# A reordered preparation of weights, with 26 matrix products whose result nobody reads

**Profiler page.** How to read it: one execution, slowest core, us unless ns; L and a number is a source line. 1 busy time by engine, 2 the same in 40 slices (tenths; PEclk the granted TensorE clock), 3 DMA queues, 4 the chain that set the end, 5 groups by cost and what they waited for, 6 DMA issues and landing times.

```text
span 953.3 us, 21294 instructions; the slowest of 8 cores (934.0 to 953.3 us)
## 1 busy us (share of the span) xinstructions
PE 890.5 (93%) x7892; PEld 566.6 (59%) x7892; DVE 754.1 (79%) x985; ACT 349.9 (37%) x411; POOL 279.3 (29%) x326
## 2 busy tenths in 40 slices
PE   0789779899999999999999999999999999999887
PEld 0567336565664757575757575666666665657653
DVE  4878778978586787979797969697979787858783
ACT  3656536252332334342424243433333333313220
POOL 0224422051231324142423232323323232302121
PEclk9989798878888999999999999999999999999999
DMA  8864636342434738373737464555454545232432
GB/s 257 272 171 105 170 67 139 85 89 45 106 73 89 134 67 156 67 155 46 166 57 138 86 136 84 126 88 123 90 121 97 117 91 125 53 89 46 116 62 89
DMA packets 213942, 104.74 MB, mean 110 GB/s; under 512 B 201169, under 2 KB 201297, under 8 KB 212817
## 3 DMA queue, kind: packets, MB, share of 16 engines
q1 hardware_dynamic: 213840, 103.37, 49.4%
q10 hardware_dynamic: 2, 0.02, 0.0%
HBM read 36.26 MB, written 16.78 MB: 56 GB/s over the span
## 4 chain that ended last, share of the span: by engine, by line
PE 77%; DVE 9%; issue 5%; DMA 3%; ACT 3%; POOL 2%; DVEq 0%; ACTq 0%; SPq 0%; POOLq 0%
PE ps_D L493 42%; PE ps_D L520 22%; PE ps_P L537 4%; PE ps_O L581 3%; PE ps_O L570 3%; PE ps_S L552 2%; DMA wst<-wf 2%; PE ps_D L503 1%; DVE bnst L964 1%; PE ps_all L605 1%; PE ps_all L607 1%; DVE R L995 1%; DMA R<-x 1%; DVE fold L1045 1%; ACT nb L729 1%
## 5 line engine op out<-in xcount | busy, mean ns | idle before, releaser
L493 PE MATMUL ps_D<-wMX,pT 128*128 128x512 f16 x1000 | 245.8, 390 | 3.0 <-DMA pT<-tk 2.1
L493 PE MATMUL ps_D<-wMY,pT 128*128 128x512 f16 x1000 | 244.2, 388 | 0.0
L400 POOL TENSOR_TENSOR R<-R,sbias 128x1024 f32<-128x1024 f32 x64 | 156.5, 2447 | 279.7 <-DVE sp L1019 135.7
L493 PEld LDWEIGHTS ps_D<-wMY,pT 128*128 128x128 f16 x1000 | 99.7, 100 | 124.2 <-issue 25.5
L493 PEld LDWEIGHTS ps_D<-wMX,pT 128*128 128x128 f16 x1000 | 93.5, 100 | 114.1 <-issue 25.7
L520 PE MATMUL ps_D<-qT,wQX 128*128 128x256 f16 x1024 | 139.4, 281 | 11.4 <-ACT wQX L846 6.6
L520 PE MATMUL ps_D<-qT,wQY 128*128 128x256 f16 x1024 | 138.8, 281 | 0.0
L964 DVE BATCH_NORM_STATS2 bnst<-R 128x6 f32<-128x512 f32 x192 | 123.9, 679 | 3.6 <-DMA R<-x 0.5
L995 DVE SCALAR_TENSOR_TENSOR R<-ps_D,scal,R 128x512 f32<-128x512 f32 x128 | 94.8, 741 | 36.9 <-PE ps_D L493 34.1
L761 ACT ACTIVATE sp<-sc 128x1024 f16<-128x1024 f32 x64 | 67.7, 1057 | 147.0 <-DVE sc L1011 147.0
L988 DVE SCALAR_TENSOR_TENSOR tk<-tk,nb 128x1024 f16<-128x1024 f16 x64 | 80.0, 1250 | 49.0 <-ACT tk L744 49.0
(11 more groups left out here) (87 smaller groups left out, 897.2 us busy)
## 6 DMA issues: line engine op xcount, KB each, us to landing
R<-x SPq DMA_DIRECT2D x32, 512.0 KB, 6.5
out<-R SPq DMA_DIRECT2D x31, 512.0 KB, 2.9
wst<-wf SPq DMA_DIRECT2D x8, 1024.0 KB, 20.4
wqA<-wq SPq DMA_DIRECT2D x12, 512.0 KB, 8.1
tst<-tab SPq DMA_DIRECT2D x2, 1024.0 KB, 17.8
wqB<-wq SPq DMA_DIRECT2D x4, 512.0 KB, 6.3
pT<-tk SPq DMA_TRANSPOSE x64, 4.4
sbias<-bias SPq DMA_DIRECT2D x1, 512.0 KB, 14.7
```

What stands on the lines that cost most here:

```text
L400: gp.tensor_tensor(r[:, :], r[:, :], sbias[:, :], op=ALU.add).then_inc(m_b[k], 1)
L493: last = pe.matmul(out[:, :], t[:, 1024 * v + 128 * kb:1024 * v + 128 * kb + 128], w[:, 1024 * kb + 512 * h:1024 * kb + 512 * (h + 1)], st ...
```

**Starting point.**

| | before |
|---|---|
| median of 3 runs | 954.35 us (953.81 to 954.9) |
| the profiled execution's own time | 954.7 us |
| span of the profiled (slowest) core, 5 | 953.3 us |
| spans of cores 0 to 5 | 951.1 to 953.3 us |
| spans of cores 6 and 7 | 934.0 and 935.1 us |
| TensorE / VectorE / ScalarE / GpSimd busy on core 5 | 93% / 79% / 37% / 29% |
| chain that ended last | TensorE 77%, VectorE 9%, issue 5% |

**Reference program.**

```python
def _ffn(x, w_freq_real, w_freq_imag, bias):
    w = jax.lax.complex(w_freq_real, w_freq_imag)      # [1024, 1024]
    y_freq = jnp.einsum('bnd,do->bno', jnp.fft.fft(x, axis=-1), w)
    return jnp.real(jnp.fft.ifft(y_freq, axis=-1)) + bias

def _attn(x, queries_weight):                          # 16 heads of 64
    q = heads(x @ queries_weight); k = heads(x); v = heads(x)
    return merge(jnp.tril(q @ k.T) @ v)                # no softmax

x = x + 0.5 * _ffn(_layernorm(x), w_freq_real, w_freq_imag, bias)
x = x + _attn(_layernorm(x), queries_weight)
x = x + 0.5 * _ffn(_layernorm(x), w_freq_real, w_freq_imag, bias)
```

**Change tried.** The steps of the preparation change places on every engine: folding and its differences are split for the first quarter of the spectrum, whose extra row is loaded into a buffer of its own and copied; ScalarE takes the transforms' first results ahead of the squares and all first-half query planes ahead of their scaling; VectorE takes `ve_rest` and the norms of kind 2 in another order. TensorE begins the FFN of groups 0 and 1, now all four halves, after two of the four weight steps, and the fourth half goes to a bank of ps_P. In the first pair, norms and planes of groups 2 and 3 move forward, and the statistics of groups 6 and 7 are computed by ScalarE as sums and sums of squares. TensorE issues 12, 6 and 8 products of 128x128 by 128x512 that nobody reads: before the last weight step of groups 0 and 1, before the first query of pair 0, and after the second query of pair 1.

```diff
+        def mv_count(k, g):
+            return g - 1 if k == 1 and g >= 8 else g + 1
...
                                  op1=ALU.mult).then_inc(m_nr, 1)
+
+        def gp_negmean(gp, g):
+            c = g - 6
+            gp.wait_ge(m_as, c + 1)
+            gp.tensor_scalar(negm[:, c:c + 1], asum[:, c:c + 1], -1.0 / D, None,
+                             op0=ALU.mult).then_inc(m_nm6, 1)
+
+        def gp_rstd_sums(gp, g):
+            c = g - 6
+            gp.wait_ge(m_aq, c + 1)
+            gp.wait_ge(m_n[1], g - 1)
+            r2 = rstd[1][g % 2]
+            gp.tensor_scalar(r2[:, 0:1], asq[:, c:c + 1], 1.0 / D, EPS, op0=ALU.mult,
+                             op1=ALU.add).then_inc(m_var, 1)
+            gp.wait_ge(m_var, c + 1)
+            gp.tensor_tensor(r2[:, 1:2], r2[:, 0:1], sexp[:, 0:1], op=ALU.pow).then_inc(m_rs[1], 1)
+            gp.wait_ge(m_rs[1], g + 1)
+            gp.wait_ge(m_nm6, c + 1)
+            gp.tensor_tensor(nmr[g % 2][:, :], negm[:, c:c + 1], r2[:, 1:2],
+                             op=ALU.mult).then_inc(m_nr, 1)
 
         def gp_bias(gp, k, g):
...
-                gp.wait_ge(m_fd, t + 1)
+                gp.wait_ge(m_fd, t + 2)
                 gp.tensor_scalar(w[:, 0:1], w[:, 2048:2049], 1.0, None,
...
             gp_rstd(gp, 2, 0)
             gp_rstd(gp, 2, 1)
-            gp_bias(gp, 1, 3)
             gp_rstd(gp, 1, 4)
             gp_rstd(gp, 1, 5)
             for P in range(NP - 1):
                 a, b, am, bm = 2 * P, 2 * P + 1, 2 * P - 2, 2 * P - 1
                 a2, b2, a4, b4 = 2 * P + 2, 2 * P + 3, 2 * P + 4, 2 * P + 5
                 a6, b6 = 2 * P + 6, 2 * P + 7
-                if P < NP - 2:
+                if P == 0:
+                    gp_rstd(gp, 2, a2)
                     gp.wait_ge(m_pv[1], b4 + 1)
                     gp_bias(gp, 1, a4)
-                    if P:
-                        gp.wait_ge(m_pv[3], bm + 1)
+                    gp_rstd(gp, 2, b2)
+                    gp.wait_ge(m_sb, s_index(b, 0) + 1)
+                    gp_bias(gp, 1, b4)
+                elif P < NP - 2:
+                    gp.wait_ge(m_pv[1], b4 + 1)
+                    gp_bias(gp, 1, a4)
+                    gp.wait_ge(m_pv[3], bm + 1)
                     gp_bias(gp, 1, b4)
                 if P:
                     gp.wait_ge(m_sb, s_index(a, 0) + 1)
                     gp_bias(gp, 3, am)
-                gp_rstd(gp, 2, a2)
-                gp_rstd(gp, 2, b2)
+                    gp_rstd(gp, 2, a2)
+                    gp_rstd(gp, 2, b2)
                 if P:
                     gp.wait_ge(m_sb, s_index(a, 1) + 1)
                     gp_bias(gp, 3, bm)
-                if P < NP - 3:
+                if P == 0:
+                    gp_negmean(gp, a6)
+                    gp_negmean(gp, b6)
+                    gp_rstd_sums(gp, a6)
+                    gp_rstd_sums(gp, b6)
+                elif P < NP - 3:
                     gp_rstd(gp, 1, a6)
                     gp_rstd(gp, 1, b6)
                 gp_rstd(gp, 3, a)
...
 
+        def unit_bank(item):
+            return ps_P[:, 0:512] if item == ("f", 1, 1, 1) else ps_D[UPOS[item] % 3]
...
                     pe.wait_ge(m_e[x], 2 * y + z + 1)
-            return ps_D[n % 3]
...
+        def pe_unread(pe, out, count):
+            for i in range(count):
+                pe.matmul(out, wMX[:, 128 * (i % 4):128 * (i % 4) + 128], wMX[:, 0:512],
+                          start=True, stop=True, skip_group_check=True)
+
         def pe_ffn_part(pe, g, h, kbs, first, final):
             t = turned(1, g)
-            out = ps_D[UPOS["f", 1, g, h] % 3]
+            out = unit_bank(("f", 1, g, h))
             for v, w in ((0, wMX), (1, wMY)):
                 for kb in kbs:
                     last = pe.matmul(out[:, :], t[:, 1024 * v + 128 * kb:1024 * v + 128 * kb + 128],
...
+            else:
+                pe.wait_ge(m_e[1], 4)
             for v, q in ((0, qX), (1, qY)):
                 for p in range(4 * w, 4 * w + 4):
...
-            for g, h in ((0, 0), (0, 1), (1, 0)):
+            pe.wait_ge(m_mx, 4)
+            pe.wait_ge(m_my, 4)
+            for g in range(2):
                 pe.wait_ge(m_t[1, g], 16)
-                pe.wait_ge(m_mx, 6)
-                pe.wait_ge(m_my, 6)
-                pe_ffn_part(pe, g, h, (0, 4, 1, 5, 2, 6), True, False)
+                for h in range(2):
+                    pe_ffn_part(pe, g, h, (0, 4, 1, 5), True, False)
+            pe.wait_ge(m_mx, 6)
+            pe.wait_ge(m_my, 6)
+            for g in range(2):
+                for h in range(2):
+                    pe_ffn_part(pe, g, h, (2, 6), False, False)
+            pe.wait_ge(m_vt, 8)
+            pe_unread(pe, ps_P[:, 512:1024], 12)
             pe.wait_ge(m_mx, 8)
             pe.wait_ge(m_my, 8)
-            for g, h in ((0, 0), (0, 1), (1, 0)):
-                pe_ffn_part(pe, g, h, (3, 7), False, True)
-            pe_ffn(pe, 1, 1, 1)
-            pe.wait_ge(m_vt, 8)
+            for g in range(2):
+                for h in range(2):
+                    pe_ffn_part(pe, g, h, (3, 7), False, True)
             for g in range(2, 4):
                 for h in range(2):
                     pe_ffn(pe, 1, g, h)
@@ -661,9 +723,13 @@
                 if P:
                     pe_state(pe, a)
                 else:
+                    pe_unread(pe, ps_P[:, 512:1024], 6)
                     pe.wait_ge(m_qw, 2)
                 pe_query(pe, P, 0)
                 pe_query(pe, P, 1)
+                if P == 1:
+                    pe.wait_ge(m_ma, 4)
+                    pe_unread(pe, ps_P[:, 0:512], 8)
                 pe_state(pe, b)
                 if P == 0:
...
 
+        def sc_sum(se, g):
+            n = NPOS[1, g]
+            se.wait_ge(m_dx[g % NSLOT], 16)
+            k2, g2 = NORMS[n - 2]
+            se.wait_ge(m_pv[k2], g2 + 1)
+            se.activation(nb[n % 2][:, :], R[g % NSLOT][:, :], AF.Copy,
+                          accum_out=asum[:, g - 6:g - 5]).then_inc(m_as, 1)
+
+        def sc_sum_squares(se, g):
+            n = NPOS[1, g]
+            se.wait_ge(m_nm6, g - 5)
+            se.wait_ge(m_as, g - 5)
+            se.activation(nb[n % 2][:, :], R[g % NSLOT][:, :], AF.Square,
+                          bias=negm[:, g - 6:g - 5],
+                          accum_out=asq[:, g - 6:g - 5]).then_inc(m_aq, 1)
+
         def sc_norm(se, k, g):
             n = NPOS[k, g]
             if n >= 2:
                 k2, g2 = NORMS[n - 2]
                 se.wait_ge(m_pv[k2], g2 + 1)
             se.wait_ge(m_nr, g + 1)
+            if g in (6, 7):
+                se.wait_ge(m_aq, g - 5)
             se.activation(nb[n % 2][:, :], R[g % NSLOT][:, :], AF.Identity,
                           bias=nmr[g % 2][:, 0:1],
...
-            se.dma_start(wst[0][0:1, :], d_wf[512:513, :]).then_inc(m_drow, 16)
+            se.dma_start(wrow[0:1, :], d_wf[512:513, :]).then_inc(m_drow, 16)
+            se.wait_ge(m_drow, 16)
+            for n in range(2):
+                se.wait_ge(m_fs, n + 1)
+                se.copy(wst[0][0:1, 2048 * n:2048 * (n + 1)],
+                        wrow[0:1, 2048 * n:2048 * (n + 1)]).then_inc(m_row, 1)
             sc_spectrum(se, 0, 0)
             sc_table(se, 0)
             sc_spectrum(se, 0, 1)
@@ -866,42 +954,43 @@
             sc_spectrum(se, 3, 0)
             sc_square(se, 0, 0)
             sc_spectrum(se, 3, 1)
+            for i in range(8, 16):
+                sc_first(se, i)
             for j in range(1, 4):
                 sc_square(se, 0, j)
-            for i in range(8, 16):
-                sc_first(se, i)
             sc_norm(se, 1, 0)
             sc_planes(se, 1, 0)
             sc_norm(se, 1, 1)
             sc_second(se, 0)
             sc_planes(se, 1, 1)
-            sc_square(se, 1, 0)
             sc_ffn_weight(se, 0)
-            sc_square(se, 1, 1)
-            sc_square(se, 1, 2)
             sc_second(se, 1)
-            sc_square(se, 1, 3)
+            for j in range(4):
+                sc_square(se, 1, j)
             sc_ffn_weight(se, 1)
+            sc_second(se, 2)
             sc_norm(se, 1, 2)
             sc_planes(se, 1, 2)
-            sc_second(se, 2)
             sc_ffn_weight(se, 2)
+            sc_second(se, 3)
             sc_norm(se, 1, 3)
-            sc_second(se, 3)
             sc_planes(se, 1, 3)
             sc_ffn_weight(se, 3)
             se.wait_ge(m_sc[1], 6)
             se.wait_ge(m_v, 4)
-            for i in range(4):
+            for i in range(8):
                 sc_query_weight(se, 0, i)
             sc_planes(se, 2, 0)
-            for i in range(4, 8):
-                sc_query_weight(se, 0, i)
+            for i in range(2):
+                sc_query_weight(se, 1, i)
+            sc_planes(se, 2, 1)
+            for i in range(2, 6):
+                sc_query_weight(se, 1, i)
             sc_root(se, 0, 0)
-            sc_planes(se, 2, 1)
+            for i in range(6, 8):
```

(175 more changed lines are left out.)

**After the run.** Faster: a run takes 4.3% less time than it did.

The changed kernel takes 912.6 us (median of 4, 911.03 to 915.24) against 954.08 us of the kernel before on the same chip: ratio 0.9567, 95% interval 0.9538 to 0.9597. The forecast was 943 us with a range of 922 to 953.

What follows compares the result with a forecast made beforehand. The prediction took TensorE to bound the kernel from about 201 us on, with waits before; 6 + 2 + 3 - 1 = 10 us off 954.35, and a little for a shorter slow stretch, gave 943 us, range 922 to 953.

Steps and rivals of the forecast that it cites:

- the 0.81 term: Denser early stretch keeps all eight cores out of the 0.81 granted clock: near 926 us, chance 3 in 10.
- What bounds the kernel: TensorE bounds from about 201 us on; before that it waits in a preparation, where alone the change can gain.
- The FFN start: Wait of 7.10 us for the third weight step: starting after two steps lets groups 0 and 1 finish about 6 us earlier.
- The query planes: Wait of 4.24 us for the scaled query planes and half-speed products behind it: 2 us gained.
- The start of pair 1: 13 us holding 10.29 us of busy time at clock 0.73: earlier norms and statistics moved off VectorE give 3 us.
- The unread products: The 26 unread products cost about 6 us at full clock, mostly inside idle time; charged at 1 us.
- The runner-up: More continuous TensorE work starts the 0.81 stretch earlier, 60 us longer, costing about 11 us: 957 us; chance of slower 0.10.

**Why the prediction was wrong.**

The measured gain of 41.5 us (954.08 to 912.6) has two causes. The main one is the new order of the instructions in the preparation and the first pairs: with all unread products left out and no pair of cores slowed, the kernel took 914.4 to 915.1 us against 938.9 us of the kernel before on the same chip, and 912.1 against 937 us on another; that is 24 to 25 us. The second is that a stretch at a granted clock of 0.81 disappears, which six of eight cores of the kernel before had in the profiled execution: it costs core 5 17.7 us between the state products (keys times values) of its groups 3 and 7, with TensorE busy in both kernels.

The steps of the prediction that failed are the sizes in its sum for the new order, 10 us where 24 to 25 were measured, and the chance of the 0.81 term, which was left out of the forecast of 943 us.

*What bounds the kernel.* It was said that TensorE bounds it from about 201 us on and waits before. Right: the lead of the changed kernel on unslowed core 7 grows to 26.8 us at the second state product of pair 1, by 0.7 us in the rest of the pair, and stays at 27.5 us up to the last state product.

*The FFN start, 6 us: wrong.* It was said that starting the first FFN after two weight steps lets groups 0 and 1 finish 6 us earlier. It does leave 16 instead of 28 products behind the fourth step, but these ran at full clock before, 0.43 us for two, so 12 fewer are 2.6 us. Putting the old start back into the new order, without unread products, cost 1.2 us behind the FFN of groups 0 and 1, 1.0 us at group 0's state product and nothing from group 2's on (913.5 us in the one execution with no slowed pair). The end of these products isn't what the first query waits for last: before the change it waited 4.24 us for the query planes from ScalarE, and in the new order, with either start, 0.5 to 1.2 us for the transposed plane qT. The long wait in front of the FFN was a wait for VectorE, and with the old start it shrank from 7.1 to 5.2 us all the same, since VectorE's own steps had moved up.

*The early part of the preparation: left out.* The sum began at the wait at 99 us. The early part (the first quarter of the spectrum folded in pieces, the transforms' first results ahead of the squares) alone, put on the kernel before, gave a ratio of 0.9933 (0.9899 to 0.9967), 6.4 us, and shifted group 0's state product from 139.7 to 133.1 us on core 7. That is more than half of what was forecast for everything.

*The query planes, 2 us: far too small.* The argument was that ScalarE and VectorE shed little work. True, and beside the point, for they were partly waiting and not working: on core 5 VectorE was busy 29.8 of the 37 us from 100 to 137 us before (10.64, 10.34 and 8.86 us in three windows) and 35.4 of 37 after (11.34, 12.69 and 11.35); it waited 6.0 us for other engines before and 0.5 after, ScalarE 21.6 and 11.4 us. With the waits of an in-order engine out of the way, the first half of all query planes was there when TensorE came to it; the two waits for them, 6.6 us together, are gone, and the two query units in between run at full clock. The lead grew by 7.5 us from group 0's to group 2's state product. No run tried this part of the order alone.

*The start of pair 1, 3 us: undersized.* From the first to the second state product of pair 1 core 7 took 15.2 us before and 9.6 after, 5.6 us. Before, it held a wait of 2.88 us for a transposed plane, eight products at half clock (1.87 us) and a wait of 2.20 us for VectorE; after, none of them. This part was not tried alone either: of the 24 us the early part has its 6.4 us and the FFN start at most 1 us from runs, and the other 17 are placed by the traces only.

*The unread products, 1 us of cost: about right.* The changed kernel took 912.93 us and its twin without them 912.07 us on one chip. That they hold the clock is seen, and that the held clock is worth nothing by itself is seen too: put into the waits of the old order, they brought the clock there to 1.00 from 0.87 and 0.74 and left the time at 939.0 to 940.9 us against 938.9.

*The stretch at 0.81: the right size, the wrong chance.* The difference of 18.2 us between two cores' spans was read correctly as its price; it was given 3 chances in 10 to vanish, and then left out of the likeliest case. It vanished in all 10 executions of the changed kernel. The runner-up, that denser work on TensorE would lengthen the stretch to 957 us, did not come true in any of these ten (its own terms, 954.35 - 10 + 11, give 955). But its mechanism cannot be dismissed: on a chip where the kernel before had no slowed pair in 8 executions, filling the waits of the old order brought one in 5 of 7, and the new order without the first 12 unread products in 5 of 10. The Trainium skill, in "TensorE: Matmul & The Clock Gate", section "Seeing it yourself", describes a limit of 13/16 of the clock once three cores of a die run dense products, for the whole die and as long as the load lasts. The traces agree with the level (0.81) and not with the rest: cores 4 and 5 had it while 6 and 7 of the same die ran at 1.00; it ended at about 315 us with TensorE fully busy; and eight cores run densely at 1.00 from 150 us on after the change. By that rule the stretch should have stayed; the measurement decides. In only three executions, none of them of the new order, all four cores of a die had a mean clock of 0.81 to 0.83.

*What is settled of its cause and what isn't.* Two things bear on it. The new order: on a chip where 10 of 11 executions of the kernel before had a slowed pair, 1 of 7 without unread products had one, but on the chip with none of 8 before it was 3 of 5; the early part of the order alone did not help (8 of 8). And the wait ahead of the last weight step: of the executions with the new order, none of 14 with that wait filled by the 12 unread products had a slowed pair, and 6 of 17 with it open had (4 of 12 with no unread product, 2 of 5 with the other 14 kept); with the old FFN start, whose wait of 5.2 us stands ahead of the third step instead, 3 of 4 had. That counts for the unread products of the first place as a guard, not yet as proof: chip by chip it is 0 of 4 against 5 of 10, and 0 of 6 against 1 of 7, and no trace of a slowed execution of the new order was kept. Filled waits are no guard in themselves, as the 5 of 7 of the old order show. So the cause of the stretch, and with it of the 17.7 us, stays open. The other 14 unread products had no effect that shows.

The range, 922 to 953 us, was wrong on the same two grounds: its lower end held the 0.81 term but only 14 us of reordering.

**What to carry to other kernels.**

An engine that waits in the middle of its instruction list is slow without being busy: before pricing a reordering, compare the busy time of every feeding engine with the length of the stretch (29.8 of 37 us here), ask what it waits for in the rest, and follow the chain back to the first instruction instead of starting at the longest wait. Dummy products that hold the clock pay only where TensorE itself paces what follows. Where cores of one execution differ by 18 us at different granted clocks, the lowered clock is a term of its own, and a change in the order of the preparation, far ahead of it, can remove it on one chip and bring it on another.

**What the hardware showed that was not expected.**

The stretch at 0.81 mostly comes on pairs of neighbouring cores, not on dies. In one execution without unread products cores 4 and 5 stood at 945.0 and 944.9 us and clocks of 0.93, cores 6 and 7 at 927.5 and 929.8 us and 0.96, and cores 0 to 3 at 907.6 to 911.0 us. The exceptions are three executions, one of the kernel before (1072.23 us), one with the early part alone (1068.95 us) and one of the old order with its waits filled (1076.75 us), in which all four cores of a die had a mean clock of 0.81 to 0.83. It depends on the chip: the kernel before had it in 0 of 8, 10 of 11 and 11 of 11 executions on three chips. On core 5 it begins within pair 0, at the second wait for the scaled query planes (151.7 to 154.0 us), and ends with TensorE fully busy; windows of core 5 before the change:

```profile
150.00:162.00 12.00, 9.66 (x114) 7.72 (x113) 8.51 (x13) 7.72 (x8) 3.03 (x7) 0.84 0.63 171
162.00:175.00 13.00, 13.00 (x125) 7.31 (x124) 12.94 (x17) 3.95 (x5) 5.32 (x6) 0.81 0.58 129
...
300.00:325.00 25.00, 25.00 (x237) 17.07 (x235) 14.76 (x19) 9.66 (x12) 9.03 (x12) 0.91 0.69 127
325.00:350.00 25.00, 25.00 (x240) 14.26 (x239) 24.54 (x35) 7.82 (x9) 6.64 (x6) 1.00 0.46 85
```
